# A message pass on one core: a register load moved behind the scalings, two chain links moved among the one-hots

### What does this kernel compute?

```python
row, col = (edge_index[0], edge_index[1])
msg_in = jnp.concatenate([x[row], edge_attr], axis=-1)
h = msg_in @ W1 + b1                                     # 256 wide
h = jax.nn.gelu(_layernorm(h, g1, be1), approximate=False)
msg = h @ W2 + b2
agg = jax.ops.segment_sum(msg, col, num_segments=x.shape[0])
```

### What was edited?

The register load for two groups stood at the end of the turn with `b == 0`, behind the last link of the chain. It now stands in the next turn, with `b == 1`, right after that turn's four scalings, and reads the same columns. In the loop over the four one-hots, a further link of the chain is taken after the first and the second one-hot. Of the ten links, four were taken among the bias additions, four among the one-hots and two after them; now six are taken among the one-hots and none after them.

```diff
                     last.then_inc(z_free, 1)
+                    if b == 1:
+                        dve.load(offs, off[0:1, bass.ds((2 * j + s // 2) * W, W)])
                     chain = iter(())
...
                         take(chain)
                         one = v.tensor_scalar(cols(sel[b], c), iota, loc[:, bass.ds(q * 4 + c, 1)], None, ALU.is_equal)
+                        if c < 2:
+                            take(chain)
                         if inside(q - 1):
                             dve.wait_ge(sum_stored, 4 * (q - 1) + c + 1)
...
                     while ch.k % 10 and inside(q + 1):
                         take(chain)
                     ch.after(ch.at + ch.k)
-                    if b == 0:
-                        dve.load(offs, off[0:1, bass.ds((2 * j + s // 2) * W, W)])
```

### What does the profiler show before the change?

One profiled execution on the slowest core, in us unless ns is written; L12 is line 12 of the kernel. 1 busy time (PEld: TensorE's weight loads), 2 busy tenths in 40 slices (PEclk: granted clock), 3 DMA queues, 4 the chain that ended last, 5 costly groups with the idle time before them and its releaser, 6 DMA issues. The chain is left out here.

```text
span 17930.2 us, 257460 instructions
## 1 busy us (share of the span) xinstructions
PE 10866.5 (61%) x55629; PEld 8596.4 (48%) x55629; DVE 10681.3 (60%) x39352; ACT 2575.9 (14%) x6436; POOL 12642.2 (71%) x13124
## 2 busy tenths in 40 slices
PE   3444454888888439999777775344446777644444
PEld 1111110677777325556566665333336666633333
DVE  7767797888888776666544445444445444344444
ACT  0000000444444214444200000000000000000000
POOL 4777767677777727777777776777755777767775
PEclk7555555999999769999855555555555555555555
DMA  3111110233333312222322224222232222322224
GB/s 119 37 38 39 39 43 23 84 89 89 88 89 89 50 38 52 52 52 52 61 52 52 52 52 78 56 52 52 52 58 61 52 52 52 49 60 52 52 52 70
DMA packets 912575, 1045.38 MB, mean 58 GB/s; under 512 B 451104, under 2 KB 720296, under 8 KB 909602
## 3 DMA queue, kind: packets, MB, share of 16 engines
q0 software_dynamic: 446464, 793.91, 19.8%
q1 hardware_dynamic: 463586, 242.56, 4.8%
q10 hardware_dynamic: 2240, 6.40, 0.1%
HBM read 909.11 MB, written 132.86 MB: 58 GB/s over the span
## 5 line engine op out<-in xcount | busy, mean ns | idle before, releaser
L973 PE MATMUL pair<-work 128*128 128x128 f32 x16640 | 3903.2, 409 | 3997.2 <-DMA work<-h_rows,idx 1806.8
L1525 DVE TENSOR_TENSOR acc<-acc,pair 128x128 f32 (+1 forms) x9984 | 3279.5, 328 | 5087.6 <-PE pair L973 3551.6
L670 POOL DMA_INDIRECT work<-h_rows,idx x4992 | 4765.1, 955 | 1918.9 <-issue 1278.8
L973 PEld LDWEIGHTS pair<-work 128*128 128x128 f32 x16640 | 3366.4, 300 | 4349.1 <-issue 3600.4
L670 POOL DMA_INDIRECT work<-l3a_rows,idx x1664 | 1578.1, 948 | 754.1 <-issue 390.3
L656 POOL DMA_INDIRECT work<-tab_p,idx x1664 | 1624.1, 976 | 674.8 <-issue 561.5
L636 POOL DMA_INDIRECT rec_d<-work,small x1568 | 1524.4, 972 | 683.3 <-issue 660.1
L670 POOL DMA_INDIRECT work<-l3b_rows,idx x1664 | 1578.0, 948 | 596.1 <-issue 389.4
L1514 DVE TENSOR_SCALAR work<-consts,loc 128x128 f32<-128x128 f32 x6656 | 1491.1, 298 | 686.1 <-DVE acc L1525 685.4
L1009 PE MATMUL pair<-work,rel 128*128 128x512 bf16 x4992 | 1157.1, 382 | 0.0
L1111 PE MATMUL pair<-w1b,work 128*128 128x256 f32 x3328 | 1022.7, 389 | 164.2 <-ACT work L749 95.8
(11 more groups left out here) (258 smaller groups left out, 14429.5 us busy)
## 6 DMA issues: line engine op xcount, KB each, us to landing
work<-h_rows,idx POOLq DMA_INDIRECT x4992
rec_d<-acc SPq DMA_DIRECT2D x8, 3762.0 KB, 44.2
acc<-rec_d SPq DMA_DIRECT2D x13, 2304.0 KB
work<-rec_d SPq DMA_DIRECT2D x208, 144.0 KB, 2.4
work<-tab_p,idx POOLq DMA_INDIRECT x1664
work<-l3a_rows,idx POOLq DMA_INDIRECT x1664
work<-l3b_rows,idx POOLq DMA_INDIRECT x1664
rec_d<-work,small POOLq DMA_INDIRECT x1568
```

The lines of the kernel that those rows point to most:

```text
L670: pool.indirect_dma_start(out=ring_128[:, slot, :], out_offset=None, in_=TABLES[n][:, :], in_offset=bass.IndirectOffsetOnAxis(ap=idx[:, t: ...
L973: last = mm(pair[h][:, at + c * P:at + (c + 1) * P], ring_128[:, slot + c, :], cols(sel_p[s], c), start=True, stop=True)
L1525: return v.tensor_tensor(dst, dst, srcv, ALU.add)
```

### How fast was the old version?

| what | value |
|---|---|
| median of three runs | 17944.82 us |
| profiled execution | 17932.01 us, its span 17930.2 us |
| scalings L1639, first to last start | 3180.8 to 5996.7 us |
| message pass, 4400 to 5200 us: TensorE busy | 701.34 us of 800 |
| VectorE busy | 717.67 us of 800 |
| ScalarE busy | 354.60 us of 800 |
| GpSimd busy | 579.40 us of 800 |
| granted TensorE clock there | 1.00 |

### What did the forecast say?

The prediction took GpSimd, at 6.70 us a group, to bound the message pass once VectorE got shorter; only 104 x 0.24 = 25 us could be won, so 17945 us gives 17920 us, range 17890 to 17948.

### What happened to the run time?

Run time went down by 0.65%.

The changed kernel takes 17827.34 us (median of four runs, 17793.92 to 17829.72) where the kernel before takes 17942.5 us in the comparison: 115 us less, ratio 0.9935 with a 95% interval of 0.9918 to 0.9952. The forecast was 17920 us, 25 us less than before, with a range of 17890 to 17948 us.

What follows compares the result with a forecast made beforehand.

Steps and rivals of the forecast that it cites:

- VectorE set the pass before: Message pass: VectorE idles at the register load, waits summing to 218.1 us, and is otherwise full from end to end.
- the load is covered: VectorE, message pass: four scalings of 1.66 us in all should cover the register load placed behind them.
- moving two links of VectorE's chain of small operations among the one-hots: VectorE, message pass: taking two trailing links from behind the last one-hot wins an estimated 0.15 us net a group.
- GpSimd becomes the limit: Message pass: VectorE alone would lose about 0.5 us a group, but GpSimd will not follow; VectorE's remaining gain becomes waiting.
- the price of GpSimd's group: GpSimd, message pass: four gathers, one placing and six times 0.30 us make 6.70 us a group, 2788 us for 416.
- room for 25 us: GpSimd's first gathers: 104 waits for TensorE of 0.84 us, 0.60 staying as issue, so 104 x 0.24 = 25 us.
- The feared loss: Message pass: moved links delay each group's last one-hot 0.2 us, 83 us in all, 18028 us; slower by over 0.2%: 0.07.

### Why was the prediction wrong?

**The main cause of the gain.** The register load at the end of every second group kept VectorE idle for 0.77 us (0.81 us ahead of the scalings against 0.04 us in a group without it), or 0.39 us a group, and VectorE's own work set the length of the message pass: TensorE's sums waited for VectorE's one-hots (188.3 us in 399 waits), its edge product came behind them, and GpSimd's next gathers waited for that product. The load still takes 0.60 us, but put right after the four scalings, 1.66 us long, it runs while they do, in 207 of its 208 times. With the load alone moved the program took 17771 us against 17908 us, 136 us less, which is all of the gain: the whole change gave 115 us in each of two comparisons (17827 against 17943, 17801 against 17916).

**Right: VectorE set the pass before.** The forecast read it from VectorE having no long wait but the one at the load (it put all 218.1 us down to the load; 52.8 us in 103 waits were left with the load alone moved, and belong to the loop's turn, which its sum did not use). With the 416 placings, GpSimd's indirect DMAs of one column of records a group, taken out of GpSimd's groups and done behind the pass, the pass of the kernel before went from 2816 to 2805 us only.

**Right: the load is covered, and moving two links of VectorE's chain of small operations among the one-hots is worth about 0.15 us a group to VectorE.** With the placings out of the way the pass took 2656 us with the load moved and 2602 us with the links moved too, so 6.40 and 6.27 us a group where VectorE needed 6.785 us: 0.385 us for the load and 0.13 us for the links.

**Right: GpSimd becomes the limit.** After the change GpSimd starts each operation 0.30 us behind the one before, and VectorE and TensorE wait for it (131.5 us for ScalarE's squares of TensorE's hidden rows, 270.7 us for gathered rows). Taking the placings out of the changed kernel's groups shortened its pass by 94 us.

**Wrong: the price of GpSimd's group.** This is the step that failed. The forecast counted four gathers, a placing, and six times 0.30 us of issue, one for each of the five and one more at the group's own wait for TensorE: 6.70 us where a group lasted 6.785 us, and so room for 25 us. The sixth 0.30 us was no work of GpSimd. The profile gave 0.57 to 0.62 us of "issue" ahead of a group's first gather in three groups of four and 0.82 us of waiting for TensorE in the fourth; the forecast took the first for a cost and only the second for a wait. Both were waits for the same thing: in either, the gather started about 0.8 us after the modelled end of TensorE's last product (0.77 to 0.82 us in 297 of 325 groups). After the change the idle time there is 0.30 us, the plain issue. So the floor before was 4 x 0.976 + 0.999 + 5 x 0.30 = 6.40 us, not 6.70. Counted over the pass, the idle time ahead of gathers was 643 us for 1642 of them, 150 us more than 0.30 us each; that, and not 25 us, was the room.

**What that makes of the time.** The pass took 2815.9 us before and 2696.6 us after. By the true floor of the gathers as they then ran, 4 x 0.985 + 0.998 + 5 x 0.30 = 6.44 us, it would be 2672 us; the measured 6.50 us has 0.06 us more, 0.04 us of it idle time ahead of gathers beyond 0.30 us each (509.1 - 1638 x 0.30 = 18 us in 410 groups).

**Where the rest of VectorE's gain went.** VectorE alone would finish the changed pass in 2602 us. The 94 us between that and 2697 us are GpSimd's, and VectorE spends them waiting for the squares: 131.5 us in the changed kernel, 8.6 us with its placings out of the way. This is why the links, worth 68 us with the load left where it was (17839 us against 17908 us), add nothing once the load is moved.

**The feared loss did not come.** The forecast's way to a slower kernel was that links ahead of the later one-hots would delay TensorE's sums and GpSimd's admission by 0.2 us a group. With the links alone the kernel became 68 us faster: a group got 0.18 us shorter.

### What carries over to other kernels?

An idle time put down to "issue" may hold a wait: compare it with the same engine's idle time between operations that wait for nothing (here 0.30 us), and look whether its end keeps a fixed distance from the end of another engine's work. Where two engines run almost level, first find each one's floor from operations that certainly waited for nothing, since what can be won is the distance to the second engine's floor. Register loads belong behind long operations of their engine that do not need them, and once the second engine leads, further savings on the first bring nothing (here the links, once the load was moved).

### What did the runs show of the hardware?

The load of eight registers (TENSOR_LOAD in the profile, 594 to 855 ns, median 597 ns in the kernel before) cost VectorE 0.77 us at the end of a turn with nothing queued, and nothing that shows behind 1.66 us of queued scalings. The Trainium skill, page "DMA: Bandwidth & Descriptors", section "Latency and other measured facts", gives about 600 ns as the floor of a `tensor_load`. The traces agree, with 597 ns; the page does not say that the load can be hidden.

Gathers differ by what VectorE does beside them. Worked out from the timelines of 3400 to 5600 us: gathers that overlap VectorE's bias additions (two operands in SBUF) by at least 0.5 us, against all others.

| kernel | overlapping: count, mean us | others: count, mean us |
|---|---|---|
| before | 328, 1.046 | 972, 0.953 |
| after | 344, 1.091 | 1017, 0.950 |
| load alone moved | 495, 1.002 | 873, 0.955 |

It is not the place in the group: before, 315 of the 328 overlapping gathers are the third of their group, after the change 337 of 344 are the first, and both times these are the long ones. That fits in part a rule of the Trainium skill, page "SBUF — State Buffer", section "SBUF: two separate sides": VectorE and GpSimd share a pair of ports, and a VectorE instruction with two SBUF inputs can hold up a GpSimd instruction that reads SBUF until it ends. The runs show that the two go together, by 0.05 to 0.14 us a gather, which is less than one addition of 0.41 us, so a hold-up for the whole of an addition does not show; no run here moved the additions alone. Over the pass it makes the changed kernel's gathers 0.985 us long on average, against 0.972 us with the load alone moved: 4 x 0.013 x 416 = 22 us, the size of the difference between their passes (2696.6 and 2679.0 us). That this is the cause of that difference is not shown.
